# Splitting queries and keys behind one fp32 transpose, with row groups filled by DMA

### What does this kernel compute?

```python
# x: (4, 512, 256), 16 query heads and 4 key heads of 16 columns
x = x + attn_moe(xn) + moe_ffn(xn)          # layer 0; the change lies in attn_moe
q = apply_rope((h @ w_q).reshape(b, l, 16, 16), cos, sin)
k = apply_rope((h @ w_k).reshape(b, l, 4, 16), cos, sin)
logits = einsum('bqhd,bkhd->bhqk', q, repeat(k, 4)) * scale   # causal mask, softmax
# then: @ v, @ w_o, 8 experts; beside it 7 routed experts and a shared one on the same xn
```

### Which lines change?

The rotary step now writes its results so that a 128-column block of queries holds eight heads, column by column (head innermost); heads alternate between two blocks, and the third block ends with the keys. Twelve fp32 transposes (three blocks of four token tiles) take these to PSUM. Behind the transpose ScalarE rounds to the high part, VectorE subtracts, ScalarE rounds to the middle part, and VectorE subtracts to the low part. Six DMAs for the keys and six for the queries then copy each part to the row groups of `kT` and `qT` where it belongs, eight from SyncE's queue and four from ScalarE's. The first score matmul waits for all twelve. Ten expert steps now stand between the split and the scores; before, eleven stood between the first splitting step and the scores. The rest of the 50 steps run at the end of the pass as before.

```diff
+Q_PARTS, K_PARTS = (0, 0, 0, 1, 1, 2), (0, 1, 2, 0, 1, 0)
-QT_DVE = (1, 3, 5)
-ACT_TILES = 2
+ROT = (2, 0, 1)
-             + [(("kt", g), "dve") for g in range(HKV)]
-             + [(("qt", i), "dve" if i in QT_DVE else "act") for i in range(HQ // 2)]
+             + [(("rot", i), "dve") for i in ROT]
-PLACES = dict(w1=0, w2=32, start=1, qkv=1, rope=4, split0=5, split1=3, qt=(2, 5, 7), p1=(1, 3, 5, 7, 9),
+PLACES = dict(w1=0, w2=32, start=1, qkv=1, rope=4, rot=10, p1=(1, 3, 5, 7, 9),
               p0=0, negm=2, nt=2, av=1, ot=1, ao=2, wo=1)
...
     experts(PLACES["rope"])
-    body.append(("split", 0))
-    experts(PLACES["split0"])
-    body.append(("split", 1))
-    experts(PLACES["split1"])
-    for g in range(HKV):
-        body.append(("kt", g))
-    for i in range(HQ // 2):
-        body.append(("qt", i))
-        if i in PLACES["qt"]:
-            experts(1)
+    body += [("rot", i) for i in ROT]
+    body += [("mid", i) for i in ROT]
+    experts(PLACES["rot"])
...
+        parts = [union[:, s * 3 * L // 2:(s + 1) * 3 * L // 2].bitcast(BF16).rearrange("p (i l) -> p i l", i=3)
+                 for s in range(3)]
+        rest = union[:, 9 * L // 2:9 * L // 2 + 3 * L].rearrange("p (i l) -> p i l", i=3)
...
+        def rotated(i, half, v):
+
+            dst = rq[:, :, i * P:min(QK, (i + 1) * P)].rearrange(
+                "p t (c two h) -> p t h c two", two=2, c=HD // 2)[:, :, :, :, half]
+            if i == 2:
+                return dst, v[:, :, HQ:HQ + HKV, :]
+            return dst, v[:, :, 0:HQ, :].rearrange("p t (h i) c -> p t h i c", i=2)[:, :, :, i, :]
...
+        def place_k(eng, s):
+
+            eng.dma_start(kT[s * HD:(s + 1) * HD, :, :], parts[K_PARTS[s]][rot_rows(2), 2, :]).then_inc(qk_in, 16)
+
+        def place_q(eng, s):
+
+            eng.dma_start(qT[s * HD:(s + 1) * HD, :, :].rearrange("c (h i) l -> c h i l", i=2),
+                          parts[Q_PARTS[s]][:, 0:2, :]).then_inc(qk_in, 16)
...
+            def place_high(b):
+
+                sp.wait_ge(split_h, 3 * b + 3)
+                for s in range(PARTS):
+                    if K_PARTS[s] == 0:
+                        place_k(sp, s)
+                for s in range(PARTS):
+                    if Q_PARTS[s] == 0:
+                        place_q(sp, s)
+
+            def place_low(b):
+
+                sp.wait_ge(split_l, 3 * b + 3)
+                place_k(sp, 2)
+                place_q(sp, 5)
...
+                    elif name == "rot":
+                        bank, n = wait_full(act, RING1, 0, b, (name, k)), rot_rows(k)
+                        act.activation(parts[0][n, k, :], bank[n, :], ACT.Copy).then_inc(split_h, 1)
+                    elif name == "mid":
+                        n = rot_rows(k)
+                        wait_done(act, RING1, 0, b, ("rot", k))
+                        act.activation(parts[1][n, k, :], rest[n, k, :], ACT.Copy).then_inc(split_m, 1)
+                        if k == ROT[-1]:
+                            act.wait_ge(split_m, 3 * b + 3)
+                            hold(act, held[0])
+                            for s in range(PARTS):
+                                if K_PARTS[s] == 1:
+                                    place_k(act, s)
+                                if Q_PARTS[s] == 1:
+                                    place_q(act, s)
...
-                        dve.tensor_tensor(dst, dst, tmp, ALU.subtract).then_inc(rope_re, 1)
...
+                        for i in ROT:
+                            place, one = rotated(i, 0, dst)
+                            ins = dve.tensor_tensor(place, one, rotated(i, 0, tmp)[1], ALU.subtract)
+                        ins.then_inc(rope_re, 1)
+                    elif name == "rot":
+                        bank, n = wait_full(dve, RING1, 0, b, (name, k)), rot_rows(k)
+                        dve.wait_ge(split_h, 3 * b + ROT.index(k) + 1)
+                        emptied(dve.tensor_tensor(rest[n, k, :], bank[n, :], parts[0][n, k, :], ALU.subtract),
+                                RING1, 0, (name, k))
+                    elif name == "mid":
+                        n = rot_rows(k)
+                        dve.wait_ge(split_m, 3 * b + ROT.index(k) + 1)
+                        dve.tensor_tensor(parts[2][n, k, :], rest[n, k, :], parts[1][n, k, :], ALU.subtract)\
                            .then_inc(split_l, 1)
...
+                    elif name == "rot":
+                        if k == ROT[0]:
+                            pe.wait_ge(rope_re, b + 1)
+                            pe.wait_ge(rope_im, b + 1)
                         bank = take_bank(pe, RING1, 0, b, (name, k))
                         for t in range(NT):
...
+                            ins = pe.transpose(bank[:, t * P:(t + 1) * P], rot_in(t, k), idf[:, :])
                         ins.then_inc(a_full[0], 1)
                     elif name == "p1":
...
                         if k == 0:
-                            wait_done(pe, RING1, 0, b, ("kt", HKV - 1))
-                            wait_done(pe, RING1, 0, b, ("qt", HQ // 2 - 1))
-                            wait_done(pe, RING1, 0, b, ("qt", HQ // 2 - 2))
+                            pe.wait_ge(qk_in, 16 * 2 * PARTS * (b + 1))
```

More of the change, by code:

```diff
@@ L219, in build @@
         rt = [mem(f"rt{i}", [P, NT, QK // 2], F32, att) for i in range(2)]
-        ks = mem("ks", [P, NT, HKV, PARTS, HD], BF16, att)
         vaug = mem("vaug", [P, NT, HKV, 32], F32, att)
@@ L234, in build, with rot_rows, rot_in @@
         union = mem("union", [P, 2 * REP * L], F32, first)
[L235 to L242, removed]
+        parts = [union[:, s * 3 * L // 2:(s + 1) * 3 * L // 2].bitcast(BF16).rearrange("p (i l) -> p i l", i=3)
+                 for s in range(3)]
+        rest = union[:, 9 * L // 2:9 * L // 2 + 3 * L].rearrange("p (i l) -> p i l", i=3)
+        def rot_rows(i):
+            return slice(0, P) if i < 2 else slice(P - HKV * HD, P)
+        def rot_in(t, i):
+            end = (i + 1) * P if i < 2 else QK
+            return rq[:, t, end - P:end]
         PT = [v.rearrange("p (j q) -> p j q", j=REP) for v in
@@ L318, in build @@
         a_free = [{w: sem(f"a_free_{w}{i}") for w in ("act", "dve")} for i in (1, 2)]
-        rope_re, rope_im, split_h, split_r, split_m, split_l = map(
-            sem, ["rope_re", "rope_im", "split_h", "split_r", "split_m", "split_l"])
+        rope_re, rope_im, split_h, split_m, split_l, qk_in = map(
+            sem, ["rope_re", "rope_im", "split_h", "split_m", "split_l", "qk_in"])
         neg_in, negm_ready, sel_done, av_done, o_out, ao_hi = map(
@@ L349, in rope_views @@
         def rope_views(i):
-            def pairs(v):
-                return v.rearrange("p t (h c two) -> p t h c two", c=HD // 2, two=2)
-            src, dst = pairs(qkv[:, :, :]), pairs(rq[:, :, :])
+            src = qkv[:, :, :].rearrange("p t (h c two) -> p t h c two", c=HD // 2, two=2)
             shape = [P, NT, HQ + HKV, HD // 2]
@@ L357, in rope_views @@
             tmp = rt[i][:, :, :].rearrange("p t (h c) -> p t h c", c=HD // 2)
-            return src[:, :, :, :, 0], src[:, :, :, :, 1], cos, sin, dst[:, :, :, :, i], tmp
+            own = union[:, 2048 * i:2048 * i + NT * QK // 2].rearrange("p (t h c) -> p t h c", t=NT, c=HD // 2)
+            return src[:, :, :, :, 0], src[:, :, :, :, 1], cos, sin, own, tmp
+        def rotated(i, half, v):
[4 more added lines that the diff above has]
+            return dst, v[:, :, 0:HQ, :].rearrange("p t (h i) c -> p t h i c", i=2)[:, :, :, i, :]
         O_CREDIT = 4
@@ L753, in _ @@
                 load_columns((xc_h, xc_l), b + 1, xc_in)
+                place_high(b)
+                place_low(b)
                 load_expert(sp, 0, b, 2)
@@ L756, in _ @@
             load_expert(sp, 0, B - 1, 1)
+            place_high(B - 1)
+            place_low(B - 1)
             load_expert(sp, 0, B - 1, 2)
@@ L967, in _ @@
                         pool.wait_ge(pool_body1, b + 1)
-                        pool.tensor_tensor(dst, dst, tmp, ALU.add).then_inc(rope_im, 1)
+                        for i in ROT:
+                            place, one = rotated(i, 1, dst)
+                            ins = pool.tensor_tensor(place, one, rotated(i, 1, tmp)[1], ALU.add)
+                        ins.then_inc(rope_im, 1)
                     elif name == "av":
@@ L1067, in _ @@
                         chain(dve.tensor_tensor(tmp, odd, sin, ALU.mult))
-                        dve.tensor_tensor(dst, dst, tmp, ALU.subtract).then_inc(rope_re, 1)
[L1069 to L1086, removed]
-                           .then_inc(split_l, 1)
[L1088 to L1096, removed]
@@ new lines, in _ @@
+                        for i in ROT:
+                            place, one = rotated(i, 0, dst)
[10 more added lines that the diff above has]
+                        dve.tensor_tensor(parts[2][n, k, :], rest[n, k, :], parts[1][n, k, :], ALU.subtract)\
+                           .then_inc(split_l, 1)
@@ L1266, in _ @@
```

(10 more changed lines are left out.)

### Where does the old version spend its time?

One profiled execution on the slowest core, in us unless ns is written; L12 is line 12 of the kernel. 1 busy time (PEld: TensorE's weight loads), 2 busy tenths in 40 slices (PEclk: granted clock), 3 DMA queues, 4 the chain that ended last, 5 costly groups with the idle time before them and its releaser, 6 DMA issues.

```text
span 900.4 us, 16064 instructions
## 1 busy us (share of the span) xinstructions
PE 802.1 (89%) x5208; PEld 620.0 (69%) x5208; DVE 552.4 (61%) x1099; ACT 383.4 (43%) x686; POOL 371.9 (41%) x308
## 2 busy tenths in 40 slices
PE   1899989889999889999889989698999976999996
PEld 1577835777835768845768845576888865888885
DVE  6677823477822477822487822558778695756755
ACT  3353266443256443256443266343534433533432
POOL 4433323243323243323253323224545425756855
PEclk9999999999989999989999999899999997999998
DMA  5301010101010001010001000120101001011100
GB/s 172 129 1 36 2 39 1 48 1 36 1 37 1 32 18 36 1 38 1 2 1 36 1 21 1 58 110 15 36 17 35 1 1 47 25 48 70 39 31 23
DMA packets 12085, 28.03 MB, mean 31 GB/s; under 512 B 2112, under 2 KB 4736, under 8 KB 11776
## 3 DMA queue, kind: packets, MB, share of 16 engines
q1 hardware_dynamic: 9728, 24.19, 7.7%
q0 software_dynamic: 576, 2.10, 0.7%
q10 hardware_dynamic: 1728, 0.98, 0.4%
HBM read 16.57 MB, written 2.10 MB: 21 GB/s over the span
## 4 chain that ended last, share of the span: by engine, by line
PE 63%; issue 12%; DVE 8%; POOL 7%; ACT 5%; DMA 2%; ACTq 1%; SPq 1%; DVEq 0%; POOLq 0%
PE PS L409 39%; PE PS L1326 5%; PE PS L1296 4%; PE PS L1316 3%; PE PS L1426 3%; PE PS L1447 3%; ACT union L852 2%; PE PS L1294 2%; POOL hid_l L487 2%; PE PS L1281 1%; DVE hid_t L481 1%; DMA gb_s<-bias_f_dram 1%; DMA qT<-negT 1%; DVE oTs L1118 1%; POOL rt L966 1%
## 5 line engine op out<-in xcount | busy, mean ns | idle before, releaser
L487 POOL TENSOR_TENSOR hid_l<-hid_t,hid_h 128x512 fp32r<-128x512 f32 x96 | 132.1, 1376 | 284.8 <-ACT hid_h L474 284.5
L409 PE MATMUL PS<-xTh,Wh 128*128 128x512 f32 x384 | 165.3, 431 | 18.9 <-DVE hid_t L481 13.8
L409 PE MATMUL PS<-xTh,Wl 128*128 128x512 f32 x384 | 153.5, 400 | 0.0
L409 PE MATMUL PS<-xTl,Wh 128*128 128x512 f32 x384 | 152.7, 398 | 0.0
L474 ACT ACTIVATE hid_h<-hid_t 128x512 fp32r<-128x512 f32 x96 | 60.6, 632 | 175.6 <-DVE hid_t L481 140.3
L499 DVE SCALAR_TENSOR_TENSOR acc<-PS,comb,acc 128x256 f32<-128x256 f32 x256 | 108.9, 477 | 40.4 <-PE PS L409 36.9
L409 PE MATMUL PS<-Wh,hid_h 128*128 128x256 f32 x384 | 115.4, 301 | 8.4 <-POOL hid_l L487 8.0
L481 DVE TENSOR_TENSOR hid_t<-hid_t,PS 128x512 f32<-128x512 f32 x96 | 65.7, 685 | 78.5 <-PE PS L409 77.0
L468 ACT ACTIVATE hid_t<-PS 128x512 f32<-128x512 f32 x96 | 57.1, 594 | 132.7 <-PE PS L409 132.6
L409 PE MATMUL PS<-Wl,hid_h 128*128 128x256 f32 x384 | 109.5, 285 | 0.0
L1105 DVE TENSOR_REDUCE mx<-PS 128x1 f32<-128x384 f32 (+3 forms) x176 | 104.1, 636 | 8.6 <-PE PS L1296 8.3
(11 more groups left out here) (223 smaller groups left out, 1562.3 us busy)
## 6 DMA issues: line engine op xcount, KB each, us to landing
wraw<-w_ffn_dram SPq DMA_DIRECT2D x9, 768.0 KB, 4.4
wraw<-w_moe_dram SPq DMA_DIRECT2D x8, 384.0 KB, 3.1
acc<-x_dram SPq DMA_DIRECT2D x4, 512.0 KB, 6.9
xc_h<-xTh SPq DMA_DIRECT2D x4, 512.0 KB, 3.2
xc_l<-xTl SPq DMA_DIRECT2D x4, 512.0 KB, 3.8
traw<-w_tern_dram SPq DMA_DIRECT2D x1, 2048.0 KB, 9.3
xd_h<-xTh SPq DMA_DIRECT2D x4, 512.0 KB, 3.2
xd_l<-xTl SPq DMA_DIRECT2D x4, 512.0 KB, 3.8
```

The source lines that it names most:

```text
L409: ins = eng.matmul(psum, lhs, rhs, start=first and n == 0, stop=last and n == 3 * len(pairs) - 1)
L487: eng.tensor_tensor(hid_l[n % 2][m][:, :], hid_t[h % 2][:, :], hid_h[n % 2][m][:, :].bitcast(F32), ALU.subtract).then_inc(s["lo_done"], 1)
```

### How long did it take before?

| what | value |
|---|---|
| median time (of 3 runs) | 902.14 us (899.49 to 903.56) |
| profiled execution | 902.04 us |
| its span | 900.4 us |
| TensorE (PE) busy | 802.1 us, 89% |
| PE weight loads | 620.0 us, 69% |
| VectorE (DVE) busy | 552.4 us, 61% |
| ScalarE (ACT) busy | 383.4 us, 43% |
| GpSimd (POOL) busy | 371.9 us, 41% |
| chain that ended last, by engine | PE 63%, issue 12%, DVE 8%, POOL 7%, ACT 5%, DMA 2% |

### What happened to the run time?

Change in run time: +1.3%.

The changed kernel takes 914.44 us (median of 4 runs, 911.97 to 914.89) against 902.85 us (4 runs, 899.49 to 905.16): a ratio of 1.0126, interval [1.0088, 1.0164]. It is slower by 1.3%. The profiled execution took 914.89 us; its span is 913.3 us.

A forecast was written before the change was run, and what follows sets the result against it. TensorE was taken to bound the rotary-to-score stretch: 3.5 us fewer transposes a pass (14 us over four), less a 1 to 2 us silu stall, net about 2.5 us a pass, 10 us in all, giving 892 us (880 to 910).

The forecast's parts named there:

- a gain of 10 us: Whole kernel: about 2.5 us saved a pass over four passes, after the TensorE stall for silu.
- 8 to 10 us with some overlap: Split stretch: time for the twelve DMAs, about 2 MB a pass, to land before the first score.
- That just fits: Split stretch: the new chain of about 15 us fits behind ten expert steps of some 1.4 us of TensorE each.
- the 15 that I had put behind ten steps: Split stretch: estimated length in us of the new chain of transposes, roundings, subtractions and DMAs before the first score.
- The roundings and subtractions, put at 6 to 7 us: Split chain: copies and subtractions estimated from 0.6 to 0.7 us per 512 columns elsewhere on the profile page.
- one expert step moves to the end of the pass, which costs no more than it saves: End of each pass: running one expert step there instead of before the scores adds no net time.
- TensorE bounded the old stretch: Rotary step's end to first score: TensorE sets the length, with only about 2.3 of 23.45 us idle.
- the net 14 us of transposes: TensorE: 80 bf16 transposes removed, 12 fp32 added per pass; net 3.5 us less a pass, 14 us over four.
- The stall of 1 to 2 us for silu: Each pass: TensorE waits 1 to 2 us because ScalarE does roundings and issues four DMAs before the next silu.
- The way to the other side: First score: 16-partition DMAs come 5 us after the expert steps each pass, about 912 us; slower by over 0.5%: chance 0.23.
- the twelve transposes at 1.4 us: Split stretch: TensorE time added per pass by 12 fp32 transposes, estimated from 16 taking 1.90 us.

### Why was the prediction wrong?

I forecast 892 us (880 to 910) and a gain of 10 us; the kernel takes 914.44 us, 11.6 us more than before.

- **Main cause.** The TensorE time that was saved turned into waiting for twelve DMAs, and these are slow because the query copies write 16 partitions at a time. Before the change TensorE set the length of the stretch from the rotary step to the first score; now a chain that ends in these DMAs sets it. In all passes but the first the first score comes 27.3 us after the rotary step begins, with ten expert steps (some 1.4 us of TensorE each) in between or with eleven. With the DMAs and their wait left out that stretch took 88.4 us in the four passes instead of 109.7, and the kernel 896.19 us; with half the query bytes the kernel took 899.48 us; with the same bytes spread over all 128 partitions 903.41 us. So the gain was eaten there. What then put the kernel behind the one before is for the most part the expert step that the change moved out of this stretch to the end of the pass: the end grew by 7.4 us over the four passes, and the time from the first score to the second pass of scores by 3.3 us. With the DMAs left out, or with the step put back (898.17 us), the kernel is faster than the one before; with the copies spread over all partitions and the step left where it is, it is level with it.
- **The step that failed first: the DMAs at "8 to 10 us with some overlap", and with it "That just fits".** I took the rate of the DMAs from a 512 KB copy between full tiles that lands in 3.2 us. The new copies went at about 130 GB/s with the DMA engines fully busy, and from the first issue to the last landing it was 17.9 us (191.88 to 209.79), twice my figure. From the end of the rotary step to the first score it was 21.6 us instead of the 15 that I had put behind ten steps. The roundings and subtractions, put at 6 to 7 us, took 5.1 us (189.55 to 194.62) and were not the fault. Copies of the same size that covered all partitions went at 320 GB/s, though their packets were half as large (1 KB instead of 2 KB), so the size and the count were no guide; the partitions of the destination were.
- **The page that bears on it.** The Trainium skill, "SBUF — State Buffer", section "Door 1: The DMA port swizzle", says that DMA bandwidth depends on how many of the 16 SBUF ports the partitions reach, and gives 436 GB/s over all of them. Sixteen adjacent partitions, counted from a multiple of 16, reach four ports by its table, so an estimate from that page is a quarter, 109 GB/s. The trace agrees in kind and is somewhat above that in size: 113 to 152 GB/s at full share with several such copies in flight, and 320 GB/s when all partitions were written.
- **The second step that failed: "one expert step moves to the end of the pass, which costs no more than it saves".** At the end it cost 1.85 us a pass (19.0 to 20.8 us from the output transposes to the sum of the branches), and the four stretches between the first and second pass of scores became 3.3 us longer (193.03 to 196.36), which also came back when the step was put back. It saved nothing, since the stretch it left was waiting anyway. The kernel before with only this move took 910.44 us against 904.32; the changed kernel with the step put back took 898.17 us, below the kernel before (ratio 0.9945 [0.9915, 0.9974]). So this is a cost of its own, which the kernel before pays too. In the profiled executions the move costs 9.9 us there and 14.5 us in the changed kernel, and most of the difference lies in the stretch: without the step it is 4.0 us shorter in the kernel before, and only 0.9 us in the changed one, which was waiting.
- **What was right.** TensorE bounded the old stretch, and the net 14 us of transposes are there: with the DMAs left out TensorE is busy 788.8 us, against 803.0 in the kernel before with the same step moved (796.9 in the changed kernel, with more time at the lower clock). They are worth having once nothing else bounds the stretch: that run is 0.8% faster than the kernel before, even with the step at the end of the pass. The stall of 1 to 2 us for silu (the experts' activation on ScalarE), which stands behind ScalarE's DMA issues, was there too (1.7 us in the second pass, 8.7 us in all), but off the path: with all twelve DMAs on SyncE's queue this stall was gone, the wait for the copies grew from 7.7 to 20.1 us, and the kernel took 921.06 us.
- **The way to the other side** that I had named, DMAs on 16 partitions each that come late, was the one that happened. I had priced it at 5 us of waiting a pass and 912 us. TensorE's own wait for the landing was only 7.7 us in all, less than half of that; that 912 came near the measured time is luck, since the step at the end of the pass made up the rest.
- **The clock, not in my sum.** I put the twelve transposes at 1.4 us. They took 2.83 us in the second pass, in a stretch partly at the lower of the two clock levels (1.2 instead of 2.4 GHz; the granted clock averages 0.83 over the 9 us from the end of the rotary step), after TensorE had stood idle for 3.7 us waiting for the rotary step. It is the same in the third and fourth passes of the run without DMAs (2.82 and 2.73 us), so the DMAs do not cause it; in the second pass of that run the twelve took 1.52 us after the same idle time. Summed over windows of 1 us, one minus the granted clock comes to 29.9 us before and 40.0 us after. That is an upper bound of what the extra half-clock time can have cost (10 us), and no run isolates it. Two runs say that it did not decide the outcome: the kernel before with the moved step had only 26.4 us of it and was slower all the same, and the changed kernel with the step put back had 38.3 us and was not.

What stays open: why the first scores take longer when the step order shifts, and how much of the loss is the lower clock. The step put back together with spread or cheaper copies was not tried.

### What carries over to other kernels?

When work leaves the engine that bounds a stretch, work out the new chain to its end, the landing of its last DMA included, and put at least as much independent work beside it as it is long; steps moved out of a stretch that has become a wait save nothing there and cost where they go (7.4 us at the end of the pass here). Price an SBUF-to-SBUF DMA by the partitions that it writes at a time, from a row of a copy with the same destination shape, not from one with the same number of bytes. A stall on a queue that is not the last to arrive can be left alone: taking the issues off ScalarE made this kernel slower (921.06 us against 914.44).

### What did the runs show of the hardware that was not expected?

- DMAs that write 16 partitions at a time keep the DMA engines fully busy at 113 to 152 GB/s; the same bytes to 128 partitions go at 320 GB/s, in packets half as large.
- Issuing a DMA did not always take the same time. With eight issues on SyncE's queue and four on ScalarE's, SyncE's took 0.59 to 0.61 us for the first four in the second pass, then 0.85, 0.98 and 1.43 us; the longest of all took 2.4 us. With all twelve on SyncE's queue none took more than 0.64 us, although earlier ones were in flight there too, and with half the query bytes on the two queues none took more than 0.87 us. Neither the DMAs in flight nor the second queue alone makes the issues long; what does is not shown. An engine that also computes is held for that time: ScalarE 2.7 us by its four in the second pass.
- Twelve fp32 transposes of 128x128 took 1.52 us at full clock, and 2.83 us where the granted clock had fallen to 0.5. After TensorE had been idle for 3.7 us they took 2.7 to 2.8 us in 17 of 18 passes (the second to fourth of the six kernels with these transposes) and 1.52 us in one.
